# Attention scores in fp32 on four row strips of TensorE, in place of bf16 parts on the whole array

**Profile.** How to read it: one execution, slowest core, us unless ns; L and a number is a source line. 1 busy time by engine, 2 the same in 40 slices (tenths; PEclk the granted TensorE clock), 3 DMA queues, 4 the chain that set the end, 5 groups by cost and what they waited for, 6 DMA issues and landing times.

```text
span 586.0 us, 11013 instructions
## 1 busy us (share of the span) xinstructions
PE 462.1 (79%) x3044; PEld 308.3 (53%) x3044; DVE 349.6 (60%) x1848; ACT 319.4 (55%) x651; POOL 225.0 (38%) x270
## 2 busy tenths in 40 slices
PE   4554399999545689889798888978999867999991
PEld 2443167667323455556565555656565434776670
DVE  4764133333227887889989898898866452234320
ACT  4343043444314468697877868777785632443430
POOL 3677203544734232230623435152111340153555
PEclk9999999999967679999999999999897857999996
DMA  9831135564425100000000000000000012555430
GB/s 278 257 134 52 57 96 166 153 178 133 128 81 204 54 2 1 4 17 2 20 14 25 11 13 23 10 25 15 24 11 29 17 42 74 155 154 161 136 121 30
DMA packets 44697, 45.54 MB, mean 78 GB/s; under 512 B 4919, under 2 KB 34128, under 8 KB 44616
## 3 DMA queue, kind: packets, MB, share of 16 engines
q1 hardware_dynamic: 40040, 36.74, 20.6%
q0 software_dynamic: 4608, 8.22, 4.3%
HBM read 29.22 MB, written 19.17 MB: 83 GB/s over the span
## 4 chain that ended last, share of the span: by engine, by line
PE 47%; DVE 25%; issue 11%; ACT 6%; POOL 5%; DMA 3%; SPq 1%; POOLq 0%; DVEq 0%; ACTq 0%
PE sc L607 11%; DVE junk L1287 7%; PE b L617 7%; PE b L596 4%; PE b L775 3%; PE sc L741 3%; POOL slots L1484 2%; PE sc L744 2%; PE sc L715 2%; PE b L562 2%; PE b L631 2%; POOL out L1504 2%; ACT qT L1033 2%; PE sc L543 2%; ACT qT L1013 1%
## 5 line engine op out<-in xcount | busy, mean ns | idle before, releaser
L1287 DVE CUSTOM_DVE_ANT_0 junk<-sc,cht 128x256 bf16<-128x256 f32 (+1 forms) x256 | 82.4, 383 | 11.7 <-PE sc L715 11.0
L1484 POOL DMA_INDIRECT slots<-pay,slot_i x64 | 64.3, 1005 | 40.1 <-issue 19.0
L952 ACT ACTIVATE hT<-sc 128x320 f32<-128x320 f32 x128 | 56.0, 437 | 42.3 <-PE sc L607 29.7
L607 PE MATMUL sc<-enT,w1s 128*128 128x320 f32 x256 | 74.9, 437 | 0.5 <-issue 0.4
L617 PE MATMUL b<-hT,w2s 128*128 128x320 f32 x256 | 73.8, 432 | 0.0
L1504 POOL DMA_INDIRECT x<-yrow,ytok x40 | 38.9, 971 | 57.5 <-DVE yrow L1261 46.5
L1504 POOL DMA_INDIRECT out<-yrow,ytok x40 | 38.9, 972 | 57.4 <-DVE yrow L1261 46.4
L741 PE MATMUL sc<-cht 128*128 128x512 bf16 (+1 forms) x128 | 47.1, 374 | 16.9 <-DVE mx L1287 16.5
L607 PEld LDWEIGHTS sc<-enT,w1s 128*128 128x128 f32 x256 | 47.6, 190 | 21.4 <-issue 3.3
L617 PEld LDWEIGHTS b<-hT,w2s 128*128 128x128 f32 x256 | 47.4, 190 | 17.7
L1025 ACT ACTIVATE probs<-sc 128x1024 f32<-128x1024 f32 x48 | 49.1, 1025 | 11.3 <-PE sc L744 11.1
(11 more groups left out here) (165 smaller groups left out, 993.8 us busy)
## 6 DMA issues: line engine op xcount, KB each, us to landing
w1s<-in_L_ffn_w SPq DMA_DIRECT2D x32, 256.0 KB
w2s<-in_L_ffn_w SPq DMA_DIRECT2D x32, 256.0 KB
slots<-fresh SPq DMA_DIRECT2D x16, 330.0 KB, 4.4
rows<-slots SPq DMA_DIRECT2D x16, 330.0 KB
xall<-in_L_attn_x SPq DMA_DIRECT2D x8, 256.0 KB
xall<-x SPq DMA_DIRECT2D x8, 256.0 KB, 2.7
out<-xall SPq DMA_DIRECT2D x8, 256.0 KB
slots<-pay,slot_i POOLq DMA_INDIRECT x64
```

The costliest lines, as they stand in the source:

```text
L607: mm(hid[f], w1s[a][:, P * f:P * (f + 1)], enT[:, :, HALF * a:HALF * (a + 1)], start=True, stop=True).then_inc(e_hid, 1)
L952: nc.scalar.activation(hT[a][:, f, :], hid[f], ACT.Gelu_apprx_tanh).then_inc(e_gelu, 1)
L1287: ins = v.tensor_tensor_reduce(junk[:, H // 2 * h + i, lo:], sc[h][:, i // G, 2 * P * (i % G) + lo:2 * P * (i % G + 1)], tab16["window"][: ...
L1484: gp.indirect_dma_start(out=slots_d[phase], out_offset=bass.IndirectOffsetOnAxis(ap=slot_i[s][:, t:t + 1], axis=0), in_=pay[s][:, t, :], i ...
```

**Old kernel.**

| | us |
|---|---|
| median of 3 runs | 581.66 (579.64 to 586.3) |
| the profiled execution | 587.93 |
| its span, first to last instruction | 586.0 |
| attention, first load landed to last scatter landed | 167.3 to 486.5 |
| first and last scores of attention (L715) | 190.05 and 448.8 |
| one steady batch of 4 tiles | 34.22 |

**Computes.**

```
q = rope(x @ Wq)  8 heads of 16;   k = rope(x @ Wk), v = x @ Wv  4 kv heads of 16, each for 2 q heads
scores = q k^T / 4 + head_scales * (q[:3].dir)(k[:3].dir)
allowed = (j <= i) & ((j < 4) | (j >= i - 127))        # window of 128, and 4 "sinks"
out = softmax(where(allowed, scores, -inf)) @ v @ Wo
```

**Change tried.**

- q and k stay fp32. A row of q or k of one tile lies as 12 heads at a pitch of 32 floats (`qk`, three buffers): 16 numbers, then one place for the maximum (q) or a one (k). Three fp32 transposes (`turn_qk`) put kv head j on partitions 32j to 32j+16; ACT copies once (`qk_copy`, 384 columns).
- A score matmul then uses 16 partitions at 32j and all 128 columns of the array: a strip of 32 rows. `cross` issues, in turn, a score of tile n in one half of the banks and a turned score of tile m in the other half, so that four consecutive matmuls name four strips and four banks.
- The negated maximum is written as fp32 beside q (`split_max`), q is transposed again with it (`turn_max`, two transposes), one copy (`max_copy`) brings it to `qmT`, and the turned scores run over 17 rows. `part`, `part_rest`, `stack` and the bf16 cut of the maximum are gone.
- For three of four tiles ACT writes the mask of each half's first bank (`mask_first`, a copy from SBUF to PSUM); PE still writes the second's by identity matmul.
- Sinks: POOL builds masked sink keys (`sink_keys`), `sink_scores` is two fp32 matmuls of 16 columns, `sink_product` four of 32 array columns. Sums, their transposes and the projection share bank b5, so `values` also waits for `o_normed` and `x_added`.
- Opening: the first half of batch 0 is rotated and bent by DVE (`first_batch`), its second projection goes to bank 7. `project` and `add` come one step later; router steps move to other tiles. POOL clears the three `qk` buffers after its third `rstds`. SP issues Wq and the head directions in two loads each and drops the load of ones.

```diff
-Q_PARTS = (0, 0, 0, 1, 1, 2)
-K_PARTS = (1, 0, 2, 0, 1, 0)
+PITCH = 32
+KR = HD + 1
+QBUF = 3
...
-        part1 = sb("part1", [P, TB, H + KV, HD], BF16)
...
-        qT = sb("qT", [KR + MR, KV, G, TB, P], BF16)
-        kT = sb("kT", [KR + MR, KV, TB, P], BF16)
+        qkT = sb("qkT", [P, TB, G + 1, P])
+        qmT = [sb(f"qmT{i}", [P, G, P]) for i in range(2)]
...
+            def turn_qk(n, t, bb, alone):
+                pe.wait_ge(a_bent, bb + 2 if bb else t // 2 + 1)
...
+                for i in range(G + 1):
+                    last = turn(b4[:, P * i:P * (i + 1)], qk[bb % QBUF][:, t, KV * i:KV * (i + 1), :].rearrange("p j w -> p (j w)"), ident)
+                last.then_inc(qk_turned, 1)
+            def masks(n, t, h, more):
+                if more:
+                    pe.wait_ge(s_maxed, (n + 1) * 2 + h + 1)
+                lo = 0 if t else 1
+                for jj in (0, 1) if t == TB - 1 else (1,):
...
+            def scores_wait(n, h):
+                pe.wait_ge(qk_copied, n + 1)
+                wait(pe, st_exp, n * 2 + h - 3)
...
+            def score(t, j, g):
                 lo = 0 if t else P
+                at = slice(PITCH * j, PITCH * j + HD)
+                bank = sc[j // 2][:, j % 2, :].rearrange("p (g k) -> p g k", g=G)
+                return mm(bank[:, g, lo:2 * P], qkT[at, t, g, :], qkT[at, t - 1:t + 1, G, :] if t else qkT[at, t, G, :],
+                          start=(g == 0), stop=(g == G - 1), skip_group_check=True)
+            def turned_score(n, t, j, kb):
+                at = slice(PITCH * j, PITCH * j + KR)
+                bank = sc[j // 2][:, j % 2, :].rearrange("p (b g q) -> p b g q", b=2, g=G)
+                return mm(bank[:, kb], qkT[at, t - 1 + kb, G, :], qmT[n % 2][at, :, :], start=False, stop=(kb == 1), skip_group_check=True)
+            def cross(n, t, h, m, u):
+                if has(n, TILES):
+                    scores_wait(n, h)
+                if has(m, TILES):
+                    pe.wait_ge(nm_copied, m + 1)
+                    if u < TB - 1:
+                        pe.wait_ge(st_masked, masked_of(m, 1 - h))
+                for i in range(2):
                     for jj in range(2):
+                        if has(n, TILES):
+                            last_s = score(t, 2 * h + jj, i)
+                        if has(m, TILES) and (u or i):
+                            last_t = turned_score(m, u, 2 * (1 - h) + jj, i)
...
             def step(b):          # PE
...
+                        masks(e, te, 1, has(k, TILES))
+                    cross(c, tc, 0, e, te)
+                        turn_max(k)
+                        turn_sums(f)
+                        project(f - 1)
+                        turn_sinks(e, te, be)
+                        turn_qk(d, td, bd, not sinks_too)
...
+                        masks(k, t, 0, has(c, TILES))
+                    cross(c, tc, 1, k, t)
                     if has(e, TILES):
                         values(e, te)
+                    if sinks_too:
+                        sink_product(te, be)
...
+            def mask_first(n, t, h):
+                act.wait_ge(s_first, (n + 1) * 2 + h + 1)
+                lo = 0 if t else 1
+                bank = sc[h][:, 0, :].rearrange("p (b g q) -> p b g q", b=2, g=G)
+                nc.scalar.copy(bank[:, lo:], tab16["turned_window"].rearrange("p (b q) -> p b q", b=2)[:, lo:].unsqueeze(2).to_broadcast([P, 2 - lo, G, P])).then_inc(st_masked, 1)
...
             def split_max(n, t, b):
                 dve.wait_ge(s_maxed, n * 2 + 2)
-                m3 = nm3[:].rearrange("p g k c -> p k g c")
...
-                link(v.tensor_copy(m3[:, :, :, 0], mg))
-                link(v.tensor_tensor(rg, mg, m3[:, :, :, 0], ALU.subtract))
-                link(v.tensor_copy(m3[:, :, :, 1], rg))
-                v.tensor_tensor(m3[:, :, :, 2], rg, m3[:, :, :, 1], ALU.subtract).then_inc(nm_split, 1)
+                most = qk[n // TB % QBUF][:, t, 0:H, HD]
...
+                    ins = v.scalar_tensor_tensor(most, mx[:, :], -1.0, nsink[:, :], ALU.mult, ALU.min)
...
+            def first_batch():
+                dve.wait_ge(q_cleared, 2 * QBUF)
+                dve.wait_ge(a_qkv_copied, 1)
+                rotate(v, link, 0, 0, a_first)
+                dve.wait_ge(a_first, 1)
+                bend(0, slice(0, TB // 2))
```

More of the change, by code:

```diff
@@ L101, in constants @@
         o += c
-    rows = np.zeros((MR, KV, T), np.float32)
-    for r in range(MR):
-        rows[r, r // 3] = 1.0
     bf16 = mybir.dt.np(BF16)
-    return (np.concatenate(list(tabs.values()), 1), at, np.concatenate(list(tabs16.values()), 1).astype(bf16), ath,
-            rows.astype(bf16))
+    return np.concatenate(list(tabs.values()), 1), at, np.concatenate(list(tabs16.values()), 1).astype(bf16), ath
 class Count:
@@ L676, in a_turn @@
             def a_turn(bb, b):
[L677 removed]
+                bank6.take(pe, bb, a_xnT, lambda bb: bb + 1)
                 for t in range(TB):
@@ L684, in a_project @@
                 pe.wait_ge(a_xnT, bb + 1)
-                bank6.take(pe, b, a_qkv_copied, lambda b: (b + 2) * 2 + half + 1)
+                bank, ps = (bank7, b7) if bb == 0 and half else (bank6, b6)
+                bank.take(pe, bb, a_qkv_copied, lambda bb: bb * 2 + half + 1)
                 for u in range(2):
-                    last = mm(b6[:, 2 * D * u:2 * D * (u + 1)], anT[:, 2 * half + u, :], wqkv[:, :],
+                    last = mm(ps[:, 2 * D * u:2 * D * (u + 1)], anT[:, 2 * half + u, :], wqkv[:, :],
@@ L704, in scores, with turn_sinks @@
-            def scores(n, t):
-                pe.wait_ge(k_copied, n + 1)
-                lo = 0 if t else P
-                for h in range(2):
-                    wait(pe, st_exp, n * 2 + h - 3)
-                    for jj in range(2):
[L712 to L718, removed]
+            def turn_sinks(n, t, bb):
+                bank4.take(pe, n, ps_copied, lambda n: bb * ST + t)
+                pe.wait_ge(ps_exp, bb * ST + t)
+                turn(b4[0:SR, (G + 1) * P:(G + 2) * P], psk[t % 2][:].rearrange("p g r -> p (g r)"), ident).then_inc(ps_turned, 1)
@@ L729, in sink_scores @@
                 last.then_inc(sink_ready, 1)
[L731 to L744, removed]
-                last.then_inc(st_ready, 1)
@@ L1378, in step @@
                     c, f = k + 1, k - 2
-                    if t == 2 and has(b + 3, B):
+                    tc = (t + 1) % TB
+                    if has(c, TILES):
+                        maxima(c, tc, 0)
+                    if has(f, TILES):
+                        output(f)
+                    if has(f - 1, TILES):
+                        add(f - 1)
+                    if 0 <= f - 1 < (B - 1) * TB and t != 2:
+                        dve.wait_ge(x_added, f)
+                        stats_of(f - 1, stats, (0,), (t + 1) % TB)
@@ L1424, in step @@
-                    if has(f, TILES):
-                        add(f)
-                    if t == 0 and has(b + 1, B):
-                        stack(b + 1, 0)
-                if b == B - 1:
-                    r_means_half(0)
+                        means((b + 3) * TB, astats, amv, aveps, a_var, now=(2, 3) if b > 0 else None)
+                    if t == 3 and b >= 0 and has(b + 1, B):
+                        sink_rows(b + 1)
             def closing():
                 logits, ranks = sc[0][:, 0, :], sc[0][:, 1, :]
+                output(TILES - 2)
```

552 lines of the change are left out of this document (291 added, 261 removed).

**After the run.** New time over old: 0.928, so faster.

| | before | after |
|---|---|---|
| median of 4 runs each, us | 583.87 (579.64 to 586.3) | 542.78 (538.59 to 555.95) |
| ratio of after to before, 95% interval | | 0.928 (0.918 to 0.938) |
| profiled execution / its span | 587.93 / 586.0 | 538.59 / 536.6 |
| x1 landed to first scores of attention | 167.42 to 190.05: 22.6 | 165.87 to 178.67: 12.8 |
| first to last scores (31 steps) | 258.8 | 218.4 |

The change is faster by 7%, 41 us in the median and 49 us between the two profiled executions. The two executions profiled are unlike: that of before lies 4 us above its median, that of after is its fastest, and the others of after are up to 17 us longer, which the experiments come to.

A forecast was written before the change was run, and what follows sets the result against it. DVE and PE, at about 90 and 85%, were taken to bind together, tied by a wait twice per tile. Steady part 31 plus opening 7 gave 38 us off the median 581.66: 544 us, range 526 to 574.

The forecast's parts named there:

- the steady part: First to last scores: 7.50 us per tile in place of 8.56, 29 of 31 steps counted, 31 us gained.
- the opening: Before the first scores: DVE rotates at once, part and stack go, two copies become one; 7 us gained (4 to 8.5).
- the term on which all rested: PE scores: a group of eight fp32 matmuls takes 1.00 us; a tile needs 2.00 in place of 1.76.
- the upper bounds of 2.0 and 4.4: PE time per score group: 2.0 us if 16 weight loads run in a row, 4.4 if passes run one behind the other.
- That rival, at 602 us: PE scores: the four strips' weight loads go one after another, 2.0 us per group, 38.0 per batch; chance 0.12.
- PE, DVE and ACT per batch: Busy time per steady batch: PE 29.25 to 28.2 us, DVE 30.68 to about 22.7, ACT 27.42 to about 23.6.
- ACT's sum: ACT per batch: 10.3 us removed, 6.5 added for copies and mask casts, 27.42 falling to about 23.6.
- The waits left: PE's idle time per steady batch: 1.8 of 4.97 us stays, giving 30.0 per batch.
- The closing: After the last scores: order changes but not work; 0, one us either way.
- the edits at nothing: Clearing `qk` (4.5 us on POOL, covered by a wait), extra SP loads, `sink_keys`, `values` and closing: counted as no gain.
- ACT's chain: Rival: ACT's norms and router copies before an exponential delay the next group; 32 us per batch, 559 us; chance 0.18.
- The clock: Rival: the clock falls to 1.2 GHz for a quarter of the time; 37 us per batch, 595 us; chance 0.07.

The follow-up runs named there:

- the run with one addition: Changed kernel plus one idle DVE addition of 768 columns per tile, result unread; median 560.22 us (549.39 to 579.93).
- the first repeat: Changed kernel run again unaltered, beside the kernel before; median 554.72 us (550.2 to 559.29), ratio to before 0.946.
- PE busy in the opening: Changed kernel plus idle PE matmuls where PE waits in the opening; median 547.22 us (539.2 to 557.27), ratio to before 0.929.
- masks by DVE: Changed kernel with DVE, not PE, writing the second bank's mask for three tiles in four; median 588.62 us, ratio to before 1.005.
- scores twice: Changed kernel with each plain score matmul issued twice on PE; median 601.24 us (589.0 to 607.34), ratio to before 1.019.

**Why the prediction was right.**

**Right in its mechanism, and partly lucky in its time.** Four strips run together; DVE's load falls by eight us, and PE becomes the engine that is late last. The time came within 1.2 us of the forecast, but the sum was not that good: it took 38 us off, and between the two profiled executions 49 went, as the steady part gave 9 and the opening 3 more than forecast. The median gained 41 only, and that it comes so near the 38 is luck. Half of that difference of 8 us is the profiled execution of before, which lies 4 above its median; the other half is that the one of after lies 4 below its median; of the executions above it the two longest had a lower mean clock (0.928 and 0.899, against 0.937).

**The scores (the term on which all rested).** 1.00 forecast, 1.07 measured, so the row of the values in the earlier trace rows was the right one to take, and the upper bounds of 2.0 and 4.4 were far off. What the strips gain depends on the row for passes in single file. The 1.10 of the earlier trace rows, 4.4 for 16, gives 4.4 / 1.07 = 4.1, but those four passes stand behind a wait of PE of 1.55 us. Four passes of the same width behind other work, in the chain of the kernel after, took less:

```profile
276.16 0.97 PE b L683 x4
```

By these 16 take 3.9, and the factor is 3.6. The Trainium skill, "TensorE: Matmul & The Clock Gate", section "Part 3: Packing small matmuls — row/col tiling", gave 3.07, an estimated 1.43 per group from the 4.4 (1.26 from the 3.9); the measurement decides for 1.07.

**Loads don't queue.** That rival, at 602 us, fell. These rows of the page (the groups by line) give the reason:

```profile
L602 PEld LDWEIGHTS sc<-enT,w1s 128*128 128x128 f32 x256 | 47.5, 190 | 20.9 <-issue 2.8
L724 PEld LDWEIGHTS sc<-qkT 16*128 16x128 f32 x512 | 43.8, 190 | 21.8 <-issue 19.5
```

A load of 16 rows lasts as long as one of 128 (190 ns). That its time goes by columns and not by rows is what the Trainium skill, "TensorE: Matmul & The Clock Gate", section "LDWEIGHTS (loading the stationary operand)", says, and the trace agrees. But 512 of 190 ns are 97 us and occupied 43.8: loads of several strips run at once. The rival was right that the loads don't get shorter, and wrong that they must then stand one behind the other.

**PE, DVE and ACT per batch.** Forecast 28.2, 22.7 and 23.6; measured 27.7, 22.3 and 22.3. The groups by line in the batch from 276.16 answer to the earlier trace rows:

```profile
L1070 ACT CAST sc<-cht 128x512 f32<-128x512 bf16 x4 | 2.4, 601 | 0.0
L1052 ACT COPY qkT<-b 128x384 f32<-128x384 f32 x5 | 2.5, 495 | 0.0
```

The cast of 512 columns was put at 0.59 and took 0.60, the copies at 0.48 and 0.38 and took 0.50 and 0.37. ACT's sum was 1.3 us too high, DVE's 0.4. Most of ACT's error lies in its start: the stretch of the earlier trace rows holds five copies by L1033, of which the sum took four away.

```profile
L1033 ACT COPY qT<-b 12x1024 bf16<-12x1024 bf16 x5 | 5.0, 1004 | 0.2
```

PE's 0.5 less is not in the scores, which came out above the forecast; in which of the smaller terms it is stays open.

**The waits left: the term that was mis-sized.** 1.8 of the 4.97 idle us were to stay, as "half of the waits for maxima and something of the others"; 0.4 to 0.9 stayed. With PE's 0.5 less, the batch is 28.3 and not 30.0. Once DVE has six us to spare, its maxima are done when PE comes to the mask, and what stays is PE's waits for ACT; the run with one addition, which takes 4.8 of the six, brings 29.4 to 30.7, about the forecast. From first to last scores 40.4 us went, where 31 were forecast.

**The opening.** 7 forecast (4 to 8.5), 9.8 measured. The chain of waits of the kernel after shows no DVE at all between the landing and the first scores (start, us, what):

```profile
163.16 2.71 DMA xall<-x
...
174.48 1.54 ACT an L937 x4
...
176.40 1.08 PE sc L538 x5
177.48 0.33 PE b L699 x3
...
178.67 0.64 PE sc L724 x8
```

Before the change the first scores came 22.6 us behind the landing, and DVE held most of the way. These are pieces of that chain:

```profile
176.87 0.61 DVE roped L439
...
184.70 0.79 DVE astats L1146 x4
...
187.71 0.86 DVE anbias L1156
```

The forecast had counted that DVE rotates at once (at 173.72 now, 7.9 us behind the landing, before at 176.87, 9.5 behind) and that `part` and half a stack go. What it left out is the other DVE work that stood before the scores: the norms of a later batch, 184.70 to 186.10 and from 187.71, and between them the second half's stack. None of it lies in front of the scores any more.

**The closing and the edits at nothing.** The closing was put at 0, one us either way, and is 1.6 longer. The clock hardly explains it: between the last scores and the last landing it was at 0.50 for 18.8 us after the change (from 414.2 and from 431.3), and for 22.9 before (from 463.64). In the new order the second half of the last tile's scores starts at 400.2, three us behind the first, where before all eight stood together; that this makes the 1.6 is not shown. The three fills of `qk` took 4.0 us of POOL (4.5 forecast) and the first scatter issued at 17.33, against 17.45 in the earlier trace rows: covered, as forecast.

**ACT's chain** did not bind: PE waited 0.4 to 0.9 us per batch for ACT, which is nearly all of its idle time. ACT is next in line, as the forecast's "with little to spare over ACT" had it. **The clock** was listed as a rival at 595 us in the steady batches, where it stayed at 1.00 in the trace of after. It came true in a milder form and not in every execution: of four traces of the changed kernel one, the first repeat, has falls in the last batches.

**What to carry to other kernels.**

Small fp32 matmuls of 16 rows can replace a bf16 detour of cuts, stacks and transposes where four of them stand on strips of their own; their price here was that of four strips of columns. When two engines alternate, take work from the one whose result the other waits for, and then read the batch again: one write of the mask, moved from PE to DVE in front of the chain, cost the whole gain. Where an execution's time varies, look at the granted clock by stretch before believing a median, and at what the engine waited for just before the clock fell.

**What the runs showed that was not expected.**

- A strip's passes don't wait for those of other strips: with the order of the list turned round, four strips still started within 0.03 us.
- Two fp32 passes of 256 columns on one strip start 0.21 to 0.22 us apart, one per round, with three other strips at work beside them.
- The granted clock. Most of its falls to 0.50 in the batches came in a wait of PE of about 0.9 us or more, or up to 2 us behind one (372.8 in the first repeat of the changed kernel, 394.6 with PE busy in the opening, 327.2 with masks by DVE). But the kernel before had 4.97 us of waits per batch and kept 1.00 there, and fell at 409.0 and 439.7 with no wait over 0.6 us in the ten us ahead; and the kernel with scores twice fell at 307.9 and 376.1 with none over 0.3. So the waits are not the whole cause, and what else decides isn't settled by these runs.
